# Scattering the sorted edge records inside two layers, and other operations for the one-hots and sums of a third

### Which function is being tuned?

```python
h = relu(layernorm(x)); x = x + gatv2(h, edges, ea16)       # softmax and sum over dst, 4 heads
h = relu(layernorm(x)); x = x + edge_conv_max(h, edges)     # segment_max over dst
h = relu(layernorm(x)); x = x + attention_gru(h, edges, ea16)  # softmax and sum over src
h = relu(layernorm(x)); x = x + gine(h, edges, ea64)
# gine: message = relu(h[dst] + ea64); sums = segment_sum(message, src)
#       then two dense layers with a layer norm between them
```

### What does the change do?

The second stage goes. In the first, VectorE works out all places at once: for each of the 98 blocks a mask of the edges of that block, a running sum of the mask along the partition into PSUM, started at the block's first place for this partition, and a copy of that sum to `posf` where the mask is set. The scatter is issued inside the first attention (two steps of five transfers in each round of four groups, 220 rounds) and inside the segment maximum (one step a round, 185 rounds); SyncE loads the features, ScalarE writes the keys and the integer places. The buffer `PT` is lent to the keys, places and records, and only its last block is cleared before a layer. In the segment sum the one-hots come from four comparisons with one column each instead of one operation over all, and ScalarE copies the edge features to PSUM, from where VectorE adds them to the gathered rows. The core of the diff:

```diff
+def steps(eng, n, body, unroll=SLOTS, end=0, fill=None, filled=0):
 
     rounds = n // unroll
     assert n % unroll == 0 and rounds > 1 + end
-    for k in range(unroll):
-        body(k, k, 0)
-    with eng.Fori(1, rounds - end) as r:
+
+    def one(r, with_fill):
         for k in range(unroll):
             body(r * unroll + k, k, r)
+            if with_fill:
+                fill(k, r)
+    one(0, fill is not None and filled > 0)
+    loop_fill = min(filled, rounds - end) if fill is not None else 1
+    if loop_fill > 1:
+        with eng.Fori(1, loop_fill) as r:
+            one(r, True)
+    if loop_fill < rounds - end:
+        with eng.Fori(loop_fill, rounds - end) as r:
+            one(r, False)
     for r in range(rounds - end, rounds):
-        for k in range(unroll):
-            body(r * unroll + k, k, r)
+        one(r, fill is not None and r < filled)
...
+                    dve.tensor_copy(kk[:, :, 0], keys[1]).then_inc(s_kk, 1)
+                    dve.tensor_copy(kk[:, :, 1], keys[0]).then_inc(s_kk, 1)
+                    dve.wait_ge(s_before, 1)
+                    dve.wait_ge(s_tab, 3 * NSL)
+                    dve.scalar_tensor_tensor(first[:], small[1][:, 5, :], 1.0, ps_f[:, 0:P], ALU.subtract, ALU.add).then_inc(s_first, 1)
+                    dve.memset(posf, 0.0).then_inc(s_first, 1)
+                    dve.wait_ge(s_first, 2)
+
+                    def rank(b):
+                        dve.tensor_scalar(mask[:], hi[1], iota_n[:, bass.ds(b, 1)], None, ALU.is_equal).then_inc(s_mask, 1)
+                        dve.wait_ge(s_mask, b + 1)
+                        dve.tensor_tensor_scan(ps_scan, mask[:], mask[:], first[:, bass.ds(b, 1)], ALU.add, ALU.bypass).then_inc(s_scan, 1)
+                        dve.wait_ge(s_scan, b + 1)
+                        settle(dve)
+                        dve.copy_predicated(posf, mask[:], ps_scan).then_inc(s_place, 1)
+                    rank(0)
+                    with dve.Fori(1, NBLK) as b:
+                        dve.wait_ge(s_place, b)
+                        rank(b)
...
-                @block.gpsimd
-                def _(pool):
-                    pool.memset(oneb[:], 1.0).then_inc(s_tri, 1)
-                    pool.wait_ge(s_tri, 1)
-
-                    pool.affine_select(out=tri[:], in_=oneb[:], compare_op=ALU.is_gt, fill=0.0, base=0,
-                                       pattern=[[1, P]], channel_multiplier=-1).then_inc(s_tri, 1)
-                    pool.wait_ge(s_rec, 16 * n_rec)
-
-                    def body(g, k, r):
-                        pool.wait_ge(s_ld[k], r * 32 + 32)
-                        pool.wait_ge(s_pos, g + 1)
-                        settle(pool)
-                        for t in range(SORT_T):
-                            pool.indirect_dma_start(rec, bass.IndirectOffsetOnAxis(ap=posi[:, k, t:t + 1], axis=0),
-                                                    rbi[:, k, t, :], None).then_inc(s_sc[k], 16)
-                    steps(pool, NSTEP, body, SS)
-                    for k in range(SS):
-                        pool.wait_ge(s_sc[k], 16 * SORT_T * (NSTEP // SS))
-
...
-                        do(dve.memset(PT[:], 0.0))
+                        do(dve.memset((PT2 if layer == 2 else PT1)[:, NB], 0.0))
...
+                if layer == 0:
+                    filler = scatter_fill(ctx, 2, 0, (1, 3), (2, 0), (1, 0), ROUNDS)
+                else:
+                    filler = None
...
-                        pipeline(act, NG, body, 2)
+                        if filler:
+                            filler.first(act)
+                            pipeline(act, NG, body, 2, fill=lambda k, r: filler.keys(act, k, r), filled=filler.rounds)
+                        else:
+                            pipeline(act, NG, body, 2)
...
+        class scatter_fill:
+            def __init__(self, ctx, per, start, at, prep, ahead, rounds):
+                self.per, self.start, self.at, self.prep, self.ahead, self.rounds = per, start, at, prep, ahead, rounds
+                self.posi = sb_in(ctx, f"posi{start}", [P, per, SORT_T], I32)
+                self.s_rows = [sem_in(ctx, f"features_landed{start}_{j}") for j in range(per)]
+                self.s_keys = [sem_in(ctx, f"keys_and_places{start}_{j}") for j in range(per)]
+                self.s_sc = [sem_in(ctx, f"scattered{start}_{j}") for j in range(per)]
+            def edges(self, j, r):
+                return bass.ds((r * self.per + (self.start + j)) * SORT_T, SORT_T)
+            def load(self, sp, k, r):
+                for j in range(self.per):
+                    if self.at[j] == k:
+                        at_least(sp, self.s_sc[j], r * (16 * SORT_T))
+                        settle(sp)
+                        sp.dma_start(rb[:, j, :, EA16:EA16 + DE], ea16v[:, self.edges(j, r), :]).then_inc(self.s_rows[j], 16)
+                        sp.dma_start(rb[:, j, :, EA64:EA64 + D], ea64v[:, self.edges(j, r), :]).then_inc(self.s_rows[j], 16)
+            def write_keys(self, act, j, r):
+                at_least(act, self.s_sc[j], r * (16 * SORT_T))
+                settle(act)
+                act.copy(rbi[:, j, :, 0:2], kk[:, self.edges(j, r), :]).then_inc(self.s_keys[j], 1)
+                act.copy(self.posi[:, j, :], posf[:, self.edges(j, r)]).then_inc(self.s_keys[j], 1)
+            def first(self, act):
+                for j in range(self.per):
+                    if self.ahead[j]:
+                        self.write_keys(act, j, 0)
+            def keys(self, act, k, r):
+                for j in range(self.per):
+                    if self.prep[j] == k and not (self.ahead[j] and isinstance(r, int) and r + 1 == self.rounds):
+                        self.write_keys(act, j, r + self.ahead[j])
+            def scatter(self, pool, k, r):
+                for j in range(self.per):
+                    if self.at[j] == k:
+                        pool.wait_ge(self.s_rows[j], r * 32 + 32)
+                        pool.wait_ge(self.s_keys[j], r * 2 + 2)
+                        settle(pool)
+                        for t in range(SORT_T):
+                            pool.indirect_dma_start(rec, bass.IndirectOffsetOnAxis(ap=self.posi[:, j, t:t + 1], axis=0),
+                                                    rbi[:, j, t, :], None).then_inc(self.s_sc[j], 16)
+            def landed(self, pool):
+                for j in range(self.per):
+                    pool.wait_ge(self.s_sc[j], 16 * SORT_T * self.rounds)
...
+                filler = scatter_fill(ctx, 1, 2 * ROUNDS, (1,), (3,), (1,), NSTEP - 2 * ROUNDS)
...
+                ps_e = ps_in(ctx, "g_ps_e", [P, 2, 512])
...
-                            at_least(sp, s_z, g - SLOTS + 1)
+                            at_least(sp, s_e, g - SLOTS + 1)
+                            at_least(sp, s_lo, g - SLOTS + 1)
...
-                            dve.tensor_tensor(oh[:, q], bcast(iota_n[:], 1, T), bcast(lo[:], 2, P), ALU.is_equal).then_inc(s_oh, 1)
+                            for t in range(T):
+                                ins = dve.tensor_scalar(oh[:, q, t, :], iota_b[:], lo[:, t:t + 1], None, ALU.is_equal)
+                            ins.then_inc(s_oh, 1)
                             dve.wait_ge(s_g[k], (r + 1) * (16 * T))
+                            dve.wait_ge(s_e, g + 1)
                             at_least(dve, s_zr, g - 1)
-                            dve.tensor_tensor(z[:, q], G[:, k], ea[:, k], ALU.add).then_inc(s_z, 1)
+                            dve.tensor_tensor(z[:, q], ps_e[:, q, 0:T * D].rearrange("p (t d) -> p t d", t=T), G[:, k], ALU.add).then_inc(s_z, 1)
...
-                        def body(g, k, r):
+                        def features(g, k, r):
+                            act.wait_ge(s_ld[k], (r + 1) * 16)
+                            at_least(act, s_z, g - 1)
+                            settle(act)
+                            act.copy(ps_e[:, k % 2, 0:T * D].rearrange("p (t d) -> p t d", t=T), ea[:, k]).then_inc(s_e, 1)
+
+                        def relu(g, k, r):
                             act.wait_ge(s_z, g + 1)
                             at_least(act, s_acc, g - 1)
                             act.activation(zr[:, k % 2], z[:, k % 2], ACT.Relu).then_inc(s_zr, 1)
-                        steps(act, NG, body)
+
+                        def body(*at):
+                            stage(features, -1, NG, *at)
+                            stage(relu, 0, NG, *at)
+                        features(0, 0, 0)
+                        pipeline(act, NG, body, 0)
```

More of the change, by code:

```diff
@@ L21 @@
 I32 = mybir.dt.int32
+I16 = mybir.dt.int16
 ALU = mybir.AluOpType
@@ L76, in stage, with pipeline @@
         f(g - lag, (k - lag) % unroll, r + (k - lag) // unroll)
-def pipeline(eng, n, body, late, unroll=SLOTS):
-    steps(eng, n, body, unroll, end=1)
+def pipeline(eng, n, body, late, unroll=SLOTS, fill=None, filled=0):
+    steps(eng, n, body, unroll, end=1, fill=fill, filled=filled)
     for g in range(n, n + late):
```

(117 more changed lines are left out.)

10 lines of the change are left out of this document (removed).

### What did one profiled run look like?

One profiled execution on the slowest core, in us unless ns is written; L12 is line 12 of the kernel. 1 busy time (PEld: TensorE's weight loads), 2 busy tenths in 40 slices (PEclk: granted clock), 3 DMA queues, 4 the chain that ended last, 5 costly groups with the idle time before them and its releaser, 6 DMA issues. The chain is left out here.

```text
span 31784.2 us, 574443 instructions
## 1 busy us (share of the span) xinstructions
PE 23165.6 (73%) x127998; PEld 15513.8 (49%) x127999; DVE 19824.9 (62%) x65602; ACT 8125.7 (26%) x22213; POOL 17320.6 (54%) x18097
## 2 busy tenths in 40 slices
PE   0222225999999999699999997999999984333333
PEld 0222223555555555366666664666666662333332
DVE  8544445777777777666666666777777774222223
ACT  0000001333333333233333333444444431000000
POOL 0677773444444444266666653555555544777772
PEclk9555555555555555555555555555555555555555
DMA  5222221111111112111111242323322241222224
GB/s 231 58 63 63 63 63 33 20 20 20 20 20 19 20 20 19 25 42 41 41 41 41 41 36 66 79 79 79 79 79 78 79 64 39 55 55 55 55 55 25
DMA packets 2621811, 1651.33 MB, mean 52 GB/s; under 512 B 1979580, under 2 KB 2227362, under 8 KB 2615410
## 3 DMA queue, kind: packets, MB, share of 16 engines
q0 software_dynamic: 606880, 853.20, 13.6%
q1 hardware_dynamic: 2014882, 797.60, 10.3%
HBM read 1340.33 MB, written 337.55 MB: 53 GB/s over the span
## 5 line engine op out<-in xcount | busy, mean ns | idle before, releaser
L698 POOL DMA_INDIRECT H<-tab,idx x3520 | 3339.0, 949 | 4513.2 <-DVE V L796 2523.9
L698 POOL DMA_INDIRECT H<-tab,rs x3520 | 3356.8, 954 | 3065.5 <-DVE V L796 2187.0
L1057 POOL DMA_INDIRECT H<-tab,m_idx x3520 | 3543.2, 1007 | 2615.4 <-DVE m_z L1101 1221.3
L1251 POOL DMA_INDIRECT g_G<-tab,g_rs x3520 | 3688.2, 1048 | 1638.8 <-issue 1079.1
L1299 PE MATMUL g_ps_a<-g_zr,g_oh 128*128 128x64 f32 x7040 | 1712.3, 425 | 3238.2 <-issue 2362.0
L403 POOL DMA_INDIRECT rec<-rb,posi x3125 | 3166.2, 1013 | 957.9 <-issue 955.5
L904 PEld LDWEIGHTS ps_a<-V,H 128*128 128x128 f32 x14080 | 2993.9, 314 | 1209.1 <-issue 1209.1
L766 DVE CUSTOM_DVE_ANT_0 junk<-ps_lb,pen 128x512 bf16<-128x512 f32 x4400 | 2900.2, 689 | 1044.3 <-PE ps_lb L867 930.3
L904 PE MATMUL ps_a<-V,H 128*128 128x68 f32 (+1 forms) x14080 | 3301.7, 411 | 72.7 <-DVE V L796 19.4
L1299 PEld LDWEIGHTS g_ps_a<-g_zr,g_oh 128*128 128x128 f32 x7040 | 1567.5, 328 | 3383.6 <-issue 2569.7
L873 PE MATMUL ps_z<-w_ea,eaT 64*128 64x288 f32 (+1 forms) x5280 | 2902.5, 681 | 2.5 <-DVE z L741 1.4
(11 more groups left out here) (257 smaller groups left out, 42826.1 us busy)
## 6 DMA issues: line engine op xcount, KB each, us to landing
rec<-rinit SPq DMA_DIRECT2D x44, 3280.0 KB
rs<-rec SPq DMA_DIRECT2D x880, 164.0 KB
g_rs<-rec SPq DMA_DIRECT2D x880, 164.0 KB
m_row<-keyp SPq DMA_DIRECT2D x880, 128.2 KB
rb<-in_ea SPq DMA_DIRECT2D x625, 160.0 KB, 2.9
H<-tab,idx POOLq DMA_INDIRECT x3520
H<-tab,m_idx POOLq DMA_INDIRECT x3520
H<-tab,rs POOLq DMA_INDIRECT x3520
```

The costliest lines, as they stand in the source:

```text
L698: pool.indirect_dma_start(G[:, k, t, :], None, table, bass.IndirectOffsetOnAxis(ap=idx[:, k, t, :], axis=0)).then_inc(s_g[k], 16)
L1057: pool.indirect_dma_start(G[:, k, t, :], None, tab1, bass.IndirectOffsetOnAxis(ap=idx[:, k, t, :], axis=0)).then_inc(s_g[k], 16)
L1251: pool.indirect_dma_start(G[:, k, t, :], None, tab3, bass.IndirectOffsetOnAxis(ap=rs[:, k, t, 1:2], axis=0)).then_inc(s_g[k], 16)
```

### How long did it take before?

| what | value |
|---|---|
| time, median of three runs | 31689.12 us |
| span of the profiled execution | 31784.2 us |
| TensorE busy | 23165.6 us (73%) |
| VectorE busy | 19824.9 us (62%) |
| ScalarE busy | 8125.7 us (26%) |
| GpSimd busy | 17320.6 us (54%) |
| GpSimd, scatter of records, line 403 | 3125 transfers, 3166.2 us busy |
| GpSimd, gathers of the four layers, lines 698 (twice), 1057, 1251 | 3520 transfers each, 3339.0, 3543.2, 3356.8, 3688.2 us busy in the layers' order |

### Did it help?

Change in run time: -9.2%.

The kernel after takes 28765.01 us (median of four runs, 28747.76 to 28770.02) against 31691.31 us (four runs, 31677.08 to 31698.85). The ratio is 0.9077 with a 95% interval of 0.9064 to 0.909, so 2926 us are gone. The forecast was 28,780 us.

What follows compares the result with a forecast made beforehand. GpSimd, issuing every indirect transfer, was taken to bound the scatter stage without waiting: 31689 - 4124 + 1270 + 50 + 250 - 320 - 60 = 28,755 us, stated as 28,780 us, range 28,300 to 29,350 us.

Steps and rivals of the forecast that it cites:

- ranking: Before the layers: VectorE ranks the edges in 98 rounds of 12 to 14 us, adding about 1270 us with small steps.
- table clears: Smaller table clears were to give back 60 us.
- scatter stage out, ranking in, first table clear: Before the first layer: 3125 scatters, 4124 us, leave the critical path as a stage; the ranking adds about 1270 us.
- first attention, with 2200 scatters: First attention: gathers 5.0 us plus 2.5 scatters 3.3 us just fit in a group of 8.61 us; 50 us allowed.
- segment maximum, with 925 scatters: Segment maximum: GpSimd becomes the bound, up to 0.45 us over each of 740 groups; 250 us taken.
- segment sum: Segment sum: both two-operand SBUF operations go, so about 90 ns of each of 3520 gathers, 320 us, should come back.
- second attention and the stretches between and after layers: Rest of the kernel: no term of its own in the prediction beyond the 60 us for smaller table clears.
- the counting pass: Pass of 3470 ns in the profile before, from which mask and predicated copy were priced at about 3.4 us or less each.

### Why was the prediction right?

The main cause of the 2926 us is that GpSimd's time for the scatters, which had been a stage on the critical path, now runs beside layers that other engines limit. GpSimd still spends 3125 x 1.3 us on scatters. With VectorE's new ranking of the edges kept and all scatters put back into one stage before the layers, the kernel took 32361.57 us, 3597 us more than the kernel after, and more than the 31663.88 us of the kernel before on the chip of that run. That stage alone lasted 3944 us, and only 360 to 397 us of it are visible when it is spread over the two layers.

The forecast of 28,780 us met 28,765 us, but partly since its errors cancel. By stages, from first gather to last, the kernel after against a second profile of the kernel before (31690.8 us), with the forecast 60 us of table clears shared evenly among the four layers:

| step | forecast, us | measured, us |
|---|---|---|
| scatter stage out, ranking in, first table clear | -2869 | 5284.8 to 2290.0: -2995 |
| first attention, with 2200 scatters | +50 | 7557.8 to 7671.6: +114 |
| segment maximum, with 925 scatters | +250 | 5743.7 to 6009.8: +266 |
| segment sum | -320 | 4751.2 to 4498.4: -253 |
| second attention and the stretches between and after layers | -45 | -77 |
| sum | -2934 | -2945 |

- That the scatters bound the old stage, and that GpSimd never waited in it, was right: with all places ready before the first scatter the stage still took 3944 us, at 958 ns a scatter and a gap of 0.30 us.
- The ranking, 98 rounds of a mask, a running sum (scan) and a predicated copy on VectorE, was forecast at 12 to 14 us a round, 1270 us. It took 1152 us, 11.8 us a round: the scan 6.74 us, the predicated copy 3.62 us, but the mask only 1.04 us, since it was priced like the counting pass of 3.47 us. That pass keeps a sum beside the comparison, and it takes 3471 ns with the same 16-bit input too; the mask keeps none, but no run took the sum alone away. The scan's 6.7 us came out, but the row it was scaled from, 1271 ns at 512 elements, gives 7.76 us in proportion, so this part of the forecast was luck. The Trainium skill, in "VectorE: DVE Perf Modes", the perf-mode tier table, lists this kind of operation with a scalar at four times the base rate from 16-bit data in SBUF. The trace goes that way: 1037 ns for the mask's 3125 elements, 3.3 times as fast as the pass with the sum.
- The segment maximum was forecast to become limited by GpSimd, 250 us. That is what happened: it takes 266 us more, 6.85 us a group instead of 6.50 us while it scatters, and GpSimd has no idle time beyond its gap of 0.30 us. With memsets of GpSimd in place of the scatters, and no transfers, the stage was about as long (6044 us), so it is GpSimd's occupied time that counts and not the traffic.
- The first attention was forecast to have just enough room, 50 us. It cost 114 us, 8.74 us a group instead of 8.61 us; without scatters the otherwise new kernel took 7569 us there, against 7672 us in the kernel after and 7688 us in a kernel with the scatters on the same chip. GpSimd did have room: its rows from 3500 to 9500 us leave 0.52 us a group free beyond its gaps, ((1172.1 + 524.0) - 0.30 x 4466) us over 686.5 groups.

```profile
L679 POOL DMA_INDIRECT H<-tab,idx x2746 | 2617.8, 953 | 1172.1 <-issue 998.6 <-DVE V L781 173.6
L1030 POOL DMA_INDIRECT rec<-PT,posi x1720 | 1686.8, 981 | 524.0 <-issue 524.0
```

  The trace shows another cost that the sum had left out: some VectorE operations of the loop became longer. By line and shape, the kernel before (6500 to 12500 us), then the kernel after (3500 to 9500 us):

```profile
L792 DVE TENSOR_SCALAR dd<-dd 128x16 f32<-128x16 f32 x697 | 122.0, 175 | 23.9
...
L775 DVE CAST mnp<-mn 128x4 bf16<-128x4 f32 x697 | 118.7, 170 | 23.7
...
L896 PE MATMUL ps_m<-mnp,ohN 128*128 128x4 bf16 x5576 | 254.1, 168 | 156.9 <-issue 156.9
```

```profile
L760 DVE CAST mnp<-mn 128x4 bf16<-128x4 f32 x687 | 195.4, 284 | 23.4
L777 DVE TENSOR_SCALAR dd<-dd 128x16 f32<-128x16 f32 x687 | 183.0, 266 | 23.5
...
L852 PE MATMUL ps_lb<-lgT,sel 8*128 8x512 bf16 x2748 | 1429.7, 613 | 19.5
...
L881 PE MATMUL ps_m<-mnp,ohN 128*128 128x4 bf16 x5496 | 243.5, 166 | 187.8 <-DVE mnp L760 109.6 <-issue 78.1
```

  The cast went from 170 to 284 ns and the operation on the exponents from 175 to 266 ns. The longer times go with GpSimd: the 187 casts that start in the first 0.5 us of an indirect transfer keep their 170 ns, the 500 that start later in one take 327 ns on average, and before the change no cast started so late in a transfer. TensorE, which limits the loop, now waits for the cast, but the idle time before these matrix products grew only from 156.9 to 187.8 us. Over all rows of the loop TensorE's idle time grew from 0.29 to 0.37 us a group (199.1 us over 697 groups, 252.6 us over 687), 0.08 of the 0.13 us. No row of VectorE or TensorE in this stretch is put down to waiting for a gather, so late gathers do not show as the reason. No run took the longer operations away, so their price stays an inference.
- The segment sum was right in its mechanism and off in its size, 253 us where 320 us were forecast. GpSimd sets the pace there, and its gathers wait for VectorE operations with two inputs in SBUF. With the addition alone put back to two SBUF inputs the gathers went from 945 to 971 ns and the stage lost 84 to 97 us; with the one-hots put back too, 1004 ns and another 116 us. The forecast took its 1048 ns from a profiled execution that had more such collisions than a second one of the same program (1020 ns, and 95 us less in the stage). With 1020 ns the term would have been (1.020 - 0.945) x 3520 = 264 us, near the measured 253 us. The Trainium skill, in "GPSIMD Engine Reference", Specifications, says that GpSimd's SBUF interfaces are shared with VectorE and that instructions with two SBUF inputs contend. The traces agree: mean excesses of 0.138 and 0.326 us for gathers under the two such operations, and none under the addition that takes one input from PSUM.
- The smaller table clears were forecast at 60 us over all four layers. Each clear went from 17.9 us to between 0.14 and 0.24 us. The stretches between layers, without the one before the first layer, became 88 us shorter; the three clears in them can make up 53 us of that, and the rest was not taken apart. The second attention became 11 us longer.

### What carries over to other kernels?

When an engine never waits in a stage and waits in others, and nothing needs the stage's result until after those others (here only the last two layers read the records), its work can be moved: what it then costs is read from its free time per group in the receiving stage (1.2 us free and 1.65 us added in the segment maximum gave 0.35 us a group more), not from its busy share of the span. Where GpSimd's indirect transfers set the pace, look at which VectorE operations run when one starts, and give those one input from PSUM or a column scalar; moving a tile to PSUM on a ScalarE with time to spare was worth 84 to 97 us here. And before a mean from one profile goes into a sum, compare that execution's time with the median: 93 us of excess were all in one row here.

### What did the runs show of the hardware that was not expected?

- The hold-up of an indirect transfer depends on its start: under the two-input operations the excess is about what is left of them after the transfer's first 0.12 us, and an operation that starts later leaves it at 0.94 us. In 4000 us of the first profile, 345 gathers that started 0.15 to 0.20 us into the one-hot comparison, with 0.525 us of it left on average, lost 0.398 us, and 155 that started 0.30 to 0.35 us ahead of it lost nothing.
- The same segment sum code lost different amounts in three traces: mean gathers of 1048 and 1020 ns in two executions of one program, 1004 ns inside the changed one, with 1326, 920 and 731 gathers held up by more than 0.05 us.
- The contention has a return path: with GpSimd busy 72% of the stretch instead of 44%, a VectorE cast of four elements a partition rose from 170 to 284 ns on average, while the 0.42 us operations with one PSUM input and the reduction stayed within 1 ns of theirs. The cast took 170 ns when it started in the first 0.5 us of an indirect transfer, and up to 428 ns when it started later in one.
- A scatter beside an idle VectorE took 958 ns, beside the old sorting chain 1013 ns and inside the segment maximum 1059 ns.
